# Norms one and two of the later tokens inside the near attention loop, and a tokenizer written out for all batches

**Trace summary.** One profiled execution on the slowest core, in us unless ns is written; L12 is line 12 of the kernel. 1 busy time (PEld: TensorE's weight loads), 2 busy tenths in 40 slices (PEclk: granted clock), 3 DMA queues, 4 the chain that ended last, 5 costly groups with the idle time before them and its releaser, 6 DMA issues. The chain is left out here.

```text
span 1836.1 us, 24673 instructions
## 1 busy us (share of the span) xinstructions
PE 1499.7 (82%) x7976; PEld 662.5 (36%) x7976; DVE 1254.0 (68%) x2397; ACT 1093.2 (60%) x1911; POOL 708.3 (39%) x753
## 2 busy tenths in 40 slices
PE   1888871899930399999999968998989989699998
PEld 0566651555510133333333333323333233333333
DVE  3666675777769657777777645665666666578876
ACT  1665636676731257777777733554655555487875
POOL 3666731330004456565565600211121121255655
PEclk9999995999975599999999978999999999799999
DMA  9444011000000275555555300000000000256565
GB/s 231 91 75 75 1 46 47 1 1 1 1 2 0 49 162 133 124 134 122 130 127 139 94 1 1 1 1 1 1 1 0 1 1 1 47 118 139 114 146 116
DMA packets 92173, 113.53 MB, mean 62 GB/s; under 512 B 42808, under 2 KB 48656, under 8 KB 90768
## 3 DMA queue, kind: packets, MB, share of 16 engines
q1 hardware_dynamic: 84664, 107.14, 26.6%
q10 hardware_dynamic: 3288, 4.80, 0.8%
q0 software_dynamic: 4096, 0.07, 0.2%
HBM read 92.92 MB, written 8.78 MB: 55 GB/s over the span
## 5 line engine op out<-in xcount | busy, mean ns | idle before, releaser
L1306 POOL TENSOR_TENSOR f_total<-f_total,f_term 128x512 f32<-128x512 f32 (+1 forms) x286 | 360.2, 1259 | 290.9 <-DVE f_term L1278 276.3
L1131 ACT ACTIVATE f_hid<-bank,bias 128x1024 f32<-128x1024 f32 (+1 forms) x312 | 326.0, 1075 | 88.3 <-PE bank L980 86.3
L980 PE MATMUL bank<-f_XT,f_w 64*128 64x512 f32 (+1 forms) x1248 | 313.4, 613 | 14.1 <-ACT f_hid L1131 14.0
L2243 DVE TENSOR_REDUCE a_nm<-bank 128x1 f32<-128x1024 f32 (+5 forms) x204 | 206.2, 1023 | 137.5 <-PE bank L2069 76.2
L2156 ACT ACTIVATE a_prb<-bank,a_nm 128x1024 f32<-128x1024 f32 (+5 forms) x204 | 194.5, 955 | 168.0 <-DVE a_nm L2243 167.1
L992 PE MATMUL bank<-f_hid,f_w 128*64 128x512 f32 (+1 forms) x1248 | 292.8, 590 | 0.2 <-DVE f_term L1278 0.2
L1278 DVE SCALAR_TENSOR_TENSOR f_term<-bank,bias,f_wb 128x512 f32<-128x512 f32 (+1 forms) x286 | 206.0, 725 | 110.6 <-PE bank L992 96.8
L2069 PE MATMUL bank<-a_QT,a_KT 64*128 64x512 f32 (+4 forms) x848 | 211.6, 572 | 41.2 <-ACT a_prb L2156 39.1
L2007 POOL TENSOR_SCALAR a_vs<-Y,a_fc,a_tot 128x64 f32<-128x64 f32 x192 | 72.6, 393 | 322.8 <-DVE a_tot L2209 316.6
L2091 PE MATMUL bank<-a_prb,a_vs 128*64 128x512 f32 (+4 forms) x848 | 181.4, 534 | 0.9 <-POOL a_vs L2007 0.9
L524 POOL DMA_INDIRECT edge_cells_dram<-edge_one,edge_cell x128 | 142.5, 1113 | 62.0 <-issue 35.1
(11 more groups left out here) (280 smaller groups left out, 2240.3 us busy)
## 6 DMA issues: line engine op xcount, KB each, us to landing
f_wb<-f_gates_dram SPq DMA_DIRECT2D x156, 512.0 KB, 6.5
edge_cells_dram<-blank ACTq DMA_DIRECT2D x4, 1024.0 KB, 10.3
edge_cells<-edge_cells_dram SPq DMA_DIRECT2D x4, 1024.0 KB, 9.2
img_row<-img_col SPq DMA_DIRECT2D x4, 841.0 KB, 12.1
img_col<-img_col SPq DMA_DIRECT2D x4, 840.8 KB, 8.3
img_row<-img_col SPq DMA_DIRECT2D x4, 826.5 KB, 15.6
img_col<-in_x_dram SPq DMA_DIRECT2D x4, 784.0 KB, 8.3
out_dram<-H SPq DMA_DIRECT2D x9, 256.0 KB, 10.1
```

The lines of the kernel that those rows point to most:

```text
L980: mm = e.matmul(hidden_bank[n % 2][:, h, 0:w], w1[h * D:(h + 1) * D, x, :], XT[h * D:(h + 1) * D, s * BANK:s * BANK + w], start=True, stop ...
L1131: e.activation(hid[n % HR][:, :, 0:w], hidden_bank[n % 2][:, :, 0:w], func, bias=bcol(name + "_b1", x)).then_inc(S["act_done"], 1)
L1306: e.tensor_tensor(total[s % 2][:, 0:w], total[s % 2][:, 0:w], term[k % TR][:, 0:w], ALU.add).then_inc(S["summed"], 1)
L2243: e.tensor_reduce(nm[t % RT][:, s:s + 1], src, axes, ALU.max, negate=True).then_inc(Z["max_ready"], 1)
```

**Starting point.**

| what | value |
|---|---|
| median of 3 runs | 1839.26 us (1838.7 to 1840.63) |
| the profiled execution | 1837.87 us |
| its span in the trace | 1836.1 us, 24673 instructions |
| TensorE busy | 1499.7 us, 82% |
| VectorE busy | 1254.0 us, 68% |
| ScalarE busy | 1093.2 us, 60% |
| GpSimd busy | 708.3 us, 39% |
| mean granted TensorE clock | 0.935 |

**Computes.**

```python
h = tok(x)                       # per pixel: t = unfold3x3(x); s = sigmoid(relu(t @ W1 + b1) @ W2 + b2)
                                 #            out = (t * s) @ W3 + b3
h = concatenate([h, txt], axis=1)
h = h + attn0(layernorm(h))      # 8 heads, mask from an edge list over node numbers 0..511, own edge always set;
                                 # attn0 itself ends in  layernorm(out + x) * gamma + beta        (norm one)
h = h + ffn0(layernorm(h))       # the layernorm here is norm two; 16 experts, top 2, ends in a norm
h = h + attn1(layernorm(h))
h = h + ffn1(layernorm(h))       # 8 experts, top 2
```

**Change tried.** In near attention the far tokens' norms one and two run between the units: VectorE takes statistics at set units (`STATS_AT`, seven tiles in each of three units), small steps on the moments follow in four rounds of two images, ScalarE takes a square root in each round, and GpSimd rescales. A tail behind the loop does both norms for the near tokens. Two barriers go. The far path, for other edge lists, calls the old norms. The tokenizer is written out for 28 chunks without a hardware loop; the split into high and low parts is gone, the gate products are F32 on two halves of 64 rows, `relu` is one instruction instead of four, and the transposes of a chunk follow four chunks later. The buffer `oT` is one instead of two. The diff, cut:

```diff
+        def tok_slot(k):
+            return psum[:, 2 + 2 * (k % GB):4 + 2 * (k % GB), :]
...
+            def first_product(c):
...
+                if c >= 1:
+                    e.wait_ge(t_relu, c)
+                for g in range(G5):
+                    for h in range(2):
+                        mm = e.matmul(bank[0][h * D:(h + 1) * D, 0:HALF], tok_w1[:, g, :],
+                                      taps(g, b % UB, j, h * ROWS // 2, (h + 1) * ROWS // 2),
+                                      start=(g == 0), stop=(g == G5 - 1))
+                mm.then_inc(t_h, 1)
+            def gate_logits(c):
+                e.wait_ge(t_relu, c + 1)
+                for g in range(G5):
+                    k = SLOT["gate", c * G5 + g]
+                    slot_free(k)
+                    for h in range(2):
+                        mm = e.matmul(tok_slot(k)[:, h, 0:HALF], tok_w2[h * D:(h + 1) * D, g, :],
+                                      h1[c % 2][h * D:(h + 1) * D, :], start=True, stop=True)
+                    mm.then_inc(t_logit, 1)
-                        e.matmul(b[:, 0:CT], W("tok_w2", g), h1_hi[c % 2][:, :], start=True, stop=False)
-                        e.matmul(b[:, 0:CT], W("tok_w2", g), h1_lo[c % 2][:, :], start=False, stop=True).then_inc(t_logit, 1)
...
+            first_product(0)
+            for c in range(NC):
+                if c + 1 < NC:
+                    first_product(c + 1)
+                gate_logits(c)
+                if c >= TLAG:
+                    turn(c - TLAG)
+                if c >= 1:
+                    last_product(c - 1)
...
+                e.activation(h1[c % 2][:, :], bank[0][:, 0:HALF], ACT.Relu, bias=bcol("tok_b1")).then_inc(t_relu, 1)
...
+        FAR_T = TPB - NEAR_T
+        SPLIT = 3
+        STATS_AT = {(0, 0): 10, (0, 1): 18, (0, 2): 22, (0, 3): 26, (1, 0): 34, (1, 1): 38, (1, 2): 42, (1, 3): 50}
+        ROUNDS = [(k, b) for k in range(2) for b in range(0, B, 2)]
+        SMALL_AT = [STATS_AT[k, b + 1] + SPLIT - 1 for k, b in ROUNDS]
...
+        def norm_moments(ch, e, st, m):
+            ch.mark(e.tensor_tensor(m[:, 0, :], st[:, :, 1], st[:, :, 4], ALU.add))
+            ch.mark(e.tensor_tensor(m[:, 1, :], st[:, :, 1], st[:, :, 4], ALU.subtract))
+            ch.link(e.tensor_tensor(m[:, 2, :], st[:, :, 2], st[:, :, 5], ALU.add))
+            ch.link(e.scalar_tensor_tensor(out=m[:, 1, :], in0=m[:, 1, :], scalar=D / 4.0, in1=m[:, 1, :],
+                                           op0=ALU.mult, op1=ALU.mult))
+            ch.link(e.tensor_tensor(m[:, 2, :], m[:, 2, :], m[:, 1, :], ALU.add))
+            e.tensor_scalar(m[:, 3, :], m[:, 2, :], 1.0 / D, LN_EPS, ALU.mult, ALU.add).then_inc(ln_var, 1)
+        def norm_factors(ch, e, m, r):
+            e.wait_ge(ln_std, r + 1)
+            ch.link(e.reciprocal(m[:, 3, :], m[:, 3, :]))
+            e.scalar_tensor_tensor(out=m[:, 4, :], in0=m[:, 0, :], scalar=-0.5, in1=m[:, 3, :],
+                                   op0=ALU.mult, op1=ALU.mult).then_inc(ln_scaled, 1)
+        def deviations(e, m, r):
+            e.wait_ge(ln_var, r + 1)
+            e.activation(m[:, 3, :], m[:, 3, :], ACT.Sqrt).then_inc(ln_std, 1)
...
         def near_gpsimd(e):
...
+            ch = Chain(e, ln_pool)
+            for r, (k, first) in enumerate(ROUNDS):
+                e.wait_ge(ln_scaled, r + 1)
+                for b in (first, first + 1):
+                    y, h = far_rows(Y, b), far_rows(H, b)
+                    ch.link(e.tensor_tensor(y, y if k == 0 else h, far_over_d(r, 3, b - first), ALU.mult))
+                    shifted = e.tensor_tensor(y, y, far_over_d(r, 4, b - first), ALU.add)
+                    if k == 0:
+                        ch.link(shifted)
+                        ch.link(e.tensor_tensor(y, y, gb[:, 0, :].unsqueeze(1).broadcast_to([P, FAR_T, D]), ALU.mult))
+                        e.tensor_tensor(h, h, y, ALU.add).then_inc(ln_added, 1)
...
         def near_scalar(e):
...
+                if u - 1 in SMALL_AT:
+                    r = SMALL_AT.index(u - 1)
+                    deviations(e, far_mom[r % 2], r)
+            for k in range(2):
+                deviations(e, near_mom[k], NROUND + k)
...
         def near_vector(e):
...
+            def far_stats(u):
+                for (k, b), at in STATS_AT.items():
+                    if 0 <= u - at < SPLIT:
+                        n, i, r = FAR_T // SPLIT, (u - at) * (FAR_T // SPLIT), ROUNDS.index((k, b - b % 2))
+                        if i == 0:
+                            if k == 0:
+                                e.wait_ge(G["far_biased"], b + 1)
+                            else:
+                                e.wait_ge(ln_added, b + 1)
+                        rows, st = far_rows((Y, H)[k], b), far_st
+                        for t in range(i, i + n):
+                            last = e.bn_stats(st[:, b % 2 * FAR_T + t, :], rows[:, t, :])
+                        if u in SMALL_AT:
+                            ch.link(last)
+                            norm_moments(ch, e, st, far_mom[r % 2])
...
+                far_stats(u)
+                if u - 2 in SMALL_AT:
+                    r = SMALL_AT.index(u - 2)
+                    norm_factors(ch, e, far_mom[r % 2], r)
+
+            y, h = near_rows(Y), near_rows(H)
...
+            for k in range(2):
+                src, m = (Y, H)[k], near_mom[k]
+                for b in range(B):
+                    for t in range(NEAR_T):
+                        last = e.bn_stats(near_st[:, b * NEAR_T + t, :], src[:, b * TPB + t, :])
+                ch.link(last)
+                norm_moments(ch, e, near_st, m)
+                norm_factors(ch, e, m, NROUND + k)
+                e.wait_ge(ln_scaled, NROUND + k + 1)
+                ch.link(e.tensor_tensor(y, (y, h)[k], near_over_d(k, 3), ALU.mult))
+                ch.link(e.tensor_tensor(y, y, near_over_d(k, 4), ALU.add))
+                if k == 0:
+                    ch.link(e.tensor_tensor(y, y, gb[:, 0, :].unsqueeze(1).unsqueeze(1).broadcast_to([P, B, NEAR_T, D]), ALU.mult))
+                    ch.link(e.tensor_tensor(h, h, y, ALU.add))
```

More of the change, by code:

```diff
@@ L89, in build @@
     cols, at = {}, 0
-    for name, n in (("tok_w2", G5 * P), ("a0_q", P), ("a0_k", P), ("a0_v", P), ("a0_o", P)):
+    for name, n in (("a0_q", P), ("a0_k", P), ("a0_v", P), ("a0_o", P)):
         cols[name] = at
@@ L115, in build @@
         tok_w1 = sb("tok_w1", [P, G5, D])
+        tok_w2 = sb("tok_w2", [P, G5, P])
         tok_w3 = sb("tok_w3", [P, G5, D])
@@ L150, in build @@
         stored = sem("stored")
-        STAGES = 9
+        STAGES = 7
         ln_dve = sem("ln_dve")
@@ L341, in weights_gpsimd @@
             e.memset(tok_w3[:, :, :], 0.0).then_inc(w_zeroed, 1)
-            c = cols["tok_w2"] + (G5 - 1) * P + D
-            e.memset(WF[:, c:c + D], 0.0).then_inc(w_zeroed, 1)
+            e.memset(tok_w2[:, G5 - 1, D:P], 0.0).then_inc(w_zeroed, 1)
             for b in range(B):
@@ L354, in weights_gpsimd @@
             e.memset(edge_one[:, :], 1.0).then_inc(blanked, 1)
-            for s in started():
-                e.sem_inc(s, START)
             e.iota(row_index[:, :], pattern=[[0, 1]], base=0, channel_multiplier=1).then_inc(nw_zeroed, 1)
@@ L386, in weights_scalar @@
                     if tap is not None:
-                        c = cols["tok_w2"] + g * P + h * D
-                        e.activation(WF[:, c:c + D], tok_w2_raw[:, :].rearrange("p (c t) -> p t c", t=TAPS)[:, tap, :],
+                        e.activation(tok_w2[:, g, h * D:(h + 1) * D], tok_w2_raw[:, :].rearrange("p (c t) -> p t c", t=TAPS)[:, tap, :],
                                      ACT.Copy).then_inc(w_sorted, 1)
@@ L475, in build @@
         tokT = [sb(f"tokT{b}", [P, NPAD], F32, ctx_t) for b in range(2)]
-        h1 = [sb(f"h1_{b}", [P, CT], F32, ctx_t) for b in range(2)]
-        h1_hi = [sb(f"h1_hi{b}", [P, CT], F32R, ctx_t) for b in range(2)]
-        h1_lo = [sb(f"h1_lo{b}", [P, CT], F32R, ctx_t) for b in range(2)]
+        h1 = [sb(f"h1_{b}", [P, HALF], F32, ctx_t) for b in range(2)]
         NG = 3
+        GB = 3
+        NC = B * CPB
+        TLAG = 4
         gate = [sb(f"gate{b}", [P, CT], F32, ctx_t) for b in range(NG)]
@@ L501, in tok_sync @@
             for b in range(UB, B):
-                e.wait_ge(t_gated, (b - UB + 1) * CPB * G5 + START)
+                e.wait_ge(t_gated, (b - UB + 1) * CPB * G5)
                 start_image(e, b)
@@ L528, in tok_gpsimd @@
                 e.wait_ge(cells_set[w], E_PER // WAYS * 16)
-        def tok_tensor(e):
[L531 to L558, removed]
-                        e.matmul(b[:, 0:CT], W("tok_w2", g), h1_hi[c % 2][:, :], start=True, stop=False)
-                        e.matmul(b[:, 0:CT], W("tok_w2", g), h1_lo[c % 2][:, :], start=False, stop=True).then_inc(t_logit, 1)
[L562 to L592, removed]
@@ L594, in tok_scalar @@
-        def tok_scalar(e):
[L595 to L616, removed]
@@ L618, in tok_vector @@
```

(240 more changed lines are left out.)

6 lines of the change are left out of this document (removed).

**After the run.** Change in run time: -3.2%.

| | before | after |
|---|---|---|
| median of 4 runs | 1839.95 us | 1781.32 us (1776.98 to 1782.49) |
| ratio, 95% interval | | 0.9677 (0.9658 to 0.9695) |
| the profiled execution, its span | 1837.87, 1836.1 us | 1780.95, 1779.1 us |
| TensorE, VectorE busy | 1499.7, 1254.0 us | 1513.1, 1191.6 us |
| ScalarE, GpSimd busy | 1093.2, 708.3 us | 1046.9, 737.8 us |

The account below looks back on a forecast made before the run. Two stretches, each with its own limit: serial norms where nothing overlaps, and attention units filled by VectorE's reduction and copy; scatters hold the tokenizer. 1839.3 - 61 + 37 - 13 = 1802 us, range 1777 to 1824.

Parts of the forecast that it names:

- Serial stretch: End of near attention to first feed-forward: norms one and two, 83 us, shrink to a 22 us tail, taking away 61 us.
- a VectorE pass over 1024 elements: In the tail behind the attention loop: one such pass was priced at 1.7 us (7.97/3 x 1024/1600).
- Growth of the loop: Attention loop: taking in the other 84 tiles' norms makes it 37 us longer.
- the term for VectorE waiting on GpSimd: Attention loop: moments of rounds two and three meet GpSimd's rescaling and wait for it, estimate 13 us.
- 94 us of its 24 steps: Attention loop: GpSimd's rescaling, estimate 94 us, hides beneath the loop; lying bare it would give 1859 us.
- the 3.55 us step: GpSimd's second step in the earlier trace; a two-operand VectorE step beside it took 2.93 us and ended with it.
- 22 us of statistics: Attention loop: 168 statistics at 0.131 us, most where VectorE waits 3.59 us for TensorE, about 6 us exposed.
- eight table loads: Attention loop: four Sqrt rounds between Exps cost two table loads each, about 10 us.
- the small steps at 8: Attention loop: four rounds of small steps add about 8 us.
- Tokenizer: Tokenizer, ended at 267.9 us before: TensorE gets ahead, GpSimd's scatters hold the stage, 13 us saved.
- the forecast 255 us: End of the tokenizer: GpSimd's scatters hold the stage until about 255 us; their last was issued at 249.6 us before.
- One reason given: Tokenizer: with cheaper gate products and no refill between image pairs TensorE gets ahead; no separate size given.

**Why the prediction was right in direction and too small in size.**

The forecast was 1802 us, from 61 us off the serial norms, 37 us onto the attention loop and 13 us off the tokenizer, with a range from 1777 to 1824; the kernel took 1781.3 us.

**Main cause.** The measured gain of 58.6 us is the sum of two parts. With the norms part alone the kernel took 1799.25 us, 41.5 less than before; with the tokenizer part alone 1823.17 us, 17.6 less. The first part is an exchange: the serial stretch between attention and feed-forward fell from 83.5 to 19.1 us, and the attention loop, which took over 84 of the 100 tiles, grew by only 22.7 us. That the new norms compute otherwise, with one statistics instruction a tile in place of two reductions, is not what saves: the tail's statistics and passes over 16 tiles, scaled to 100 with its small steps and barrier, give about 80 us in a serial stretch (estimate).

**Serial stretch: predicted 61 us, measured 64.5.** The step held: 22 us were forecast for the tail and 19.1 measured. The forecast took 1.7 us for a VectorE pass over 1024 elements, from passes that ran beside GpSimd; alone they took 1.22 us.

**Growth of the loop: predicted 37 us, measured 22.7. This is the sum that was mis-sized**, and in it the term for VectorE waiting on GpSimd: 13 us predicted for two rounds, while the trace shows one such wait, of 1.9 us. The mechanism is real. With the second round of small steps moved two units forward, into GpSimd's rescaling, two steps took 2.99 and 3.04 us instead of 0.23 and the loop grew by another 5.9 us. What was mis-sized is GpSimd: the forecast made 94 us of its 24 steps without showing from what. The old norms' GpSimd steps, 4.44 and 5.01 us over 1600 elements, come to about 93 us; the 3.55 us step that the forecast quotes gives 72; they took 63.4 us. So GpSimd's first round was over 22.4 us after it began, just as VectorE's next small steps came. That it ended there, and not a few us later, is luck: the forecast had the two meet. The Trainium skill ("SBUF — State Buffer", section "Who interferes with whom") states that a VectorE instruction with two SBUF inputs contends with a GpSimd instruction that reads SBUF. This case's traces agree: each of these long steps, 1.97, 2.99 and 3.04 us, ended within 0.1 us of a GpSimd step's end.

**Statistics and table loads.** The forecast left 6 us of 22 us of statistics bare; with six sevenths of them left out the loop grew by 9.2 us less, so this was probably too low. It priced eight table loads at 10 us and the small steps at 8; with a plain copy in place of the square root, so no loads, the loop grew by 6.7 us less, so the loads' share was probably too high. Both differences carry a margin: the changed loop itself, unedited, grew by 19.8 us instead of 22.7 in the run with half of the scatters. The Trainium skill ("ScalarE: Activation LUTs", section "What ACT_TABLE_LOAD costs") gives 1283 ns for a load, and 2.66 us for a switch with a drain of 1380 ns. The trace agrees on the load, 1.28 us, and shows no such drain: two loads and the square root between them filled 2.8 us. The two removals need not add, and what the small steps cost by themselves was not tried. One cost the forecast left out: inside the changed loop TensorE ran in part at 1.2 GHz and was busy 167.3 us instead of 158.0. The terms that were too low and the terms that were too high thus cancelled in part.

**Tokenizer: predicted 13 us, measured 18.** That GpSimd's scatters become the floor was right: VectorE stood 6.15 us for them, and with half the scatters norm zero began at 244.5 us instead of 249.9. The floor itself came 5 us earlier than the forecast 255 us: the last scatter was issued 3.6 us earlier and the barrier opened 2.8 us after its end. One reason given was wrong: the gate products did not become cheaper. TensorE was busy 196.0 us before and 197.1 after, and the ten gate products of a chunk filled about 2.5 us in both. What went is its waiting for sigmoids, 19.8 us down to 1.2. Before, the sigmoids stood behind four relu instructions of 1.81 us a chunk, now behind one of 0.45 us, and ScalarE fell from 132.8 to 90.4 us of work; the order of the products and their buffers changed too, and which of these ended the waits was not tried apart. Without the scatters' floor the written-out tokenizer saves about 23 us (267.9 to 244.5).

**What to carry to other kernels.**

Work that stands alone between two barriers costs its whole length; put between the units of a loop it costs what the loop's engines cannot hide, here 22.7 us for 84% of the tiles. That cost is read from the starts of the units, not from busy shares, and the same loop can differ by 3 us between runs, so that smaller differences prove nothing. When VectorE's two-operand steps share a loop with GpSimd, place them where GpSimd's batch has ended: small steps moved two units earlier, into it, cost 5.9 us. Before pricing a faster stage, look for the engine that runs beside it to the same barrier, since it can become the floor, as GpSimd's scatters did here.

**What the runs showed of the hardware.**

TensorE's granted clock fell inside the changed loop. Windows of the kernel before and of the changed kernel, the granted clock being the third number from the end:

```profile
400.00:420.00 20.00, 17.77 (x122) 11.35 (x122) 15.31 (x20) 14.11 (x26) 0.00 (x0) 1.00 0.01 1
...
440.00:460.00 20.00, 17.76 (x122) 10.62 (x115) 13.48 (x18) 12.61 (x24) 0.00 (x0) 1.00 0.00 0
```

```profile
405.00:418.00 13.00, 11.91 (x86) 6.22 (x83) 11.60 (x32) 8.27 (x15) 7.44 (x3) 1.00 0.01 1
418.00:428.00 10.00, 7.89 (x43) 5.20 (x42) 7.72 (x11) 8.43 (x14) 8.31 (x4) 0.83 0.00 0
...
450.00:470.00 20.00, 16.84 (x104) 9.43 (x102) 14.39 (x39) 12.92 (x22) 9.72 (x4) 0.85 0.00 1
```

Before, it stayed at 1.00 (2.4 GHz) behind the first 27 us of the loop. In the changed kernel it is 0.83 to 0.91, a mix of 2.4 and 1.2 GHz, in the stretches around each round of small steps. For the same 1076 matmuls TensorE was busy 167.3 us instead of 158.0 us, so a part of the loop's growth is TensorE at the lower level. In the second round it had stood waiting for an Exp behind the table loads just before:

```profile
420.77 0.50 PE L1497 MATMUL bank<-a_k,a_q 32*128 32x512 f32 x2 [1.18 <-ACT a_prob L1614]
421.20 0.60 PE L1500 MATMUL bank<-mask,ident_bf 128*128 128x512 bf16 x2
421.64 1.71 PE L1509 MATMUL bank<-ident,a_prob 128*128 128x128 f32 x8
```

Eight transposes took 1.71 us there and 1.04 us elsewhere. But the table loads alone do not bring this about. The first line below is the same work without the loads (a plain copy in place of the root): the clock fell around the third round all the same. The second and third are the second and third rounds with the loads and only one seventh of the statistics: it stayed at 1.00.

```profile
428.00:450.00 22.00, 18.94 (x118) 10.79 (x116) 16.56 (x54) 11.85 (x22) 12.01 (x5) 0.87 0.00 1
```

```profile
418.00:428.00 10.00, 8.49 (x55) 5.61 (x56) 9.19 (x14) 9.49 (x16) 8.94 (x4) 1.00 0.00 0
450.00:470.00 20.00, 17.84 (x126) 10.69 (x126) 14.48 (x22) 14.64 (x27) 9.72 (x4) 1.00 0.00 1
```

So what is put between the units can cost TensorE's clock beside its own time, and how the cost divides stays open. On GpSimd, a step over 1344 elements whose second operand is one factor per token took 2.44 us, and 3.04 us with two full operands or a row of 64 weights. Why the scatters ended sooner (mean 1113 to 1076 ns) was not tried.
